# Source one-hots of 2048 columns written as two operations of 1024 columns

**Profile.** One profiled execution on the slowest core, in us unless ns is written; L12 is line 12 of the kernel. 1 busy time (PEld: TensorE's weight loads), 2 busy tenths in 40 slices (PEclk: granted clock), 3 DMA queues, 4 the chain that ended last, 5 costly groups with the idle time before them and its releaser, 6 DMA issues. The chain is left out here.

```text
span 5068.9 us, 93316 instructions
## 1 busy us (share of the span) xinstructions
PE 3592.5 (71%) x19488; PEld 1835.0 (36%) x19489; DVE 3380.0 (67%) x6936; ACT 1962.2 (39%) x3402; POOL 2345.8 (46%) x2369
## 2 busy tenths in 40 slices
PE   1788888998254344444456757748999999988887
PEld 0222222222243122222335434425555555543335
DVE  5777767766676677878882242247777777778882
ACT  1244556665122455555551011114555555640001
POOL 1777777750000777777750000017777777730000
PEclk9789999999555655666665878859999999999995
DMA  1111111110000211111113000013333333322220
GB/s 27 24 29 31 33 34 36 35 33 25 23 0 2 57 29 31 30 29 29 30 26 160 2 3 2 2 40 106 106 106 107 107 108 104 103 68 60 60 60 11
DMA packets 243567, 241.84 MB, mean 48 GB/s; under 512 B 114711, under 2 KB 183512, under 8 KB 242544
## 3 DMA queue, kind: packets, MB, share of 16 engines
q1 hardware_dynamic: 166736, 141.76, 9.4%
q0 software_dynamic: 75264, 77.62, 7.2%
q10 hardware_dynamic: 1440, 21.12, 1.0%
HBM read 180.20 MB, written 60.08 MB: 47 GB/s over the span
## 5 line engine op out<-in xcount | busy, mean ns | idle before, releaser
L546 POOL DMA_INDIRECT products_slots<-table,edges_src_i x784 | 741.8, 946 | 786.1 <-POOLq L84 547.4
L546 POOL DMA_INDIRECT flow_rows<-table,l_src_i x784 | 832.5, 1062 | 286.3 <-issue 250.0
L546 POOL DMA_INDIRECT l_G<-table,edges_src_i x784 | 763.7, 974 | 333.6 <-issue 238.6
L1147 PE MATMUL products_acc<-products_parts,products_oh 128*128 128x288 f16 x1952 | 443.4, 417 | 562.2 <-DVE products_oh L1074 562.2
L1777 PE MATMUL flow_acc<-flow_srcs,flow_hl 128*128 128x512 f16 x3136 | 701.4, 382 | 0.0
L1671 DVE TENSOR_SCALAR flow_srcs<-l_ids,l_src_f 128x2048 f16<-128x2048 f16 x784 | 533.1, 745 | 4.8 <-PE flow_acc L1777 0.3
L1147 PEld LDWEIGHTS products_acc<-products_parts,products_oh 128*128 x1952 | 267.0, 137 | 738.6 <-issue 603.4
L420 DVE TENSOR_SCALAR logit_offs<-early_cell,early_off 128x128 f16 x976 | 268.4, 275 | 327.2 <-PE logit_acc L508 207.1
L461 ACT ACTIVATE logit_r<-logit_z,logit_bias 128x512 f32<-128x512 f32 x392 | 247.6, 683 | 524.3 <-PE logit_z L492 524.3
L492 PE MATMUL logit_z<-logit_r,logit_w_edge 128*128 128x512 f32 x784 | 423.9, 667 | 11.5 <-issue 8.0
L1777 PEld LDWEIGHTS flow_acc<-flow_srcs,flow_hl 128*128 128x128 f16 x3136 | 300.4, 98 | 354.3 <-issue 9.8
(11 more groups left out here) (419 smaller groups left out, 5655.6 us busy)
## 6 DMA issues: line engine op xcount, KB each, us to landing
flow_dstb<-dst SPq DMA_DIRECT2D x98, 256.0 KB
hidden<-flow_hl SPq DMA_DIRECT2D x98, 256.0 KB
back_hl<-hidden SPq DMA_DIRECT2D x98, 256.0 KB, 2.6
counts<-logit_row SPq DMA_DIRECT2D x196, 100.0 KB
l_CT<-counts ACTq DMA_DIRECT2D x6, 3200.0 KB, 29.3
l_G<-table,edges_src_i POOLq DMA_INDIRECT x784, 2.4
products_slots<-table,edges_src_i POOLq DMA_INDIRECT x784, 2.3
flow_rows<-table,l_src_i POOLq DMA_INDIRECT x784
```

What stands on the lines that cost most here:

```text
L546: e.indirect_dma_start(place(u, j), None, table, bass.IndirectOffsetOnAxis(ap=g.src_i[:, c:c + 1].bitcast(U32), axis=0)).then_inc(landed(u ...
L1147: m = e.matmul(acc[:, ds(h, 1), q, 0:width].rearrange("p a f -> p (a f)"), oh[:, ds(h, 1), j, :].rearrange("p a n -> p (a n)"), parts[:, k ...
```

**Old kernel.**

| what | value |
|---|---|
| time, median of 3 runs | 5076.18 us |
| the profiled execution: time, span | 5070.91 us, 5068.9 us |
| source one-hots (L1671): first and last start | 3429.7 us, 4517.4 us |
| source one-hots: count, mean of one | 784, 745 ns |
| TensorE busy, 3900 to 4100 us | 192.85 of 200 us |
| VectorE busy, same stretch | 156.11 of 200 us |
| ScalarE busy, same stretch | 117.87 of 200 us |
| GpSimd busy, same stretch | 153.35 of 200 us |
| TensorE's granted clock, same stretch | 0.98 |
| VectorE's `pre` (L1678) waiting for gathered rows, 3700 to 4300 us | 101.2 us, 44 times |
| VectorE's `pre` waiting for TensorE's `ph`, same stretch | 9.8 us, 6 times |

**Task.**

```python
def _L3_gnn_ref(x, edge_index, edge_attr, Wf1, bf1, Wf2, bf2, Wn1, bn1, Wn2, bn2):
    past, future = (edge_index[0], edge_index[1])
    x_p = x[past]
    x_f = x[future]
    flow_fwd = jnp.concatenate([x_f, x_p, edge_attr], axis=1)
    flow_bwd = jnp.concatenate([x_p, x_f, edge_attr], axis=1)
    flow_total_in = jnp.concatenate([flow_fwd, flow_bwd], axis=0)
    flow_processed = _mlp(flow_total_in, Wf1, bf1, Wf2, bf2)
    dest = jnp.concatenate([future, past], axis=0)
    flow_total = jax.ops.segment_sum(flow_processed, dest, num_segments=x.shape[0])
    return _mlp(flow_total, Wn1, bn1, Wn2, bn2)
```

**Modification.** Each source one-hot is written by two comparisons, of columns 0 to 1023 and of 1024 to 2047, and the second one signals that the one-hot is there. The wait ahead of it, the buffers and the matmuls stay.

```diff
                     for j in range(JP):
                         c = tt * JP + j
                         e.wait_ge(s_sused, c + 1 + JP)
-                        e.tensor_scalar(srcs[:, j, :], g.ids16[:, 0:W1], g.src_f[:, ds(c, 1)], None, ALU.is_equal).then_inc(s_src, 1)
+                        for h in range(2):
+                            n = slice(h * W1 // 2, (h + 1) * W1 // 2)
+                            m = e.tensor_scalar(srcs[:, j, n], g.ids16[:, n], g.src_f[:, ds(c, 1)], None, ALU.is_equal)
+                        m.then_inc(s_src, 1)
```

**Forecast.** GpSimd's gathers were taken to pace the last layer's main loop; larger gather losses and longer exposure, less a smaller first-gather loss, net 0.5 to 0.6 us a step, times 98, some 54 us: 5130 us, range 5045 to 5175.

**Outcome.** Run time went up by 3.4%.

The changed kernel takes 5245.82 us (median of 4 runs, 5234.64 to 5247.85) against 5074.59 us before (4 runs, 5064.95 to 5076.59): 171 us more, a ratio of 1.0337 with a 95% interval of 1.0317 to 1.0357. The span of the profiled execution grew from 5068.9 to 5232.8 us.

What follows compares the result with a forecast made beforehand.

Steps and rivals of the forecast that it cites:

- GpSimd paces the loop: Last layer's main loop, 98 steps: GpSimd issues gathers almost without a pause, 0.30 us apart, and VectorE waits for rows.
- VectorE gets about 1.1 us a step more, and that alone is hidden: Source one-hots: sixteen short comparisons take about 6.4 us against 5.37, some 105 us in all, hidden by VectorE's waits.
- The forecast spacing of 0.40 us: Source one-hots: a 1024-column comparison takes 0.48 us, following ones overlap by some 0.08; three span only about 1.20 us.
- A gather beside the one-hots misses the third operation's end and comes every 1.60 us: Gathers beside one-hots: waiting for the fourth end loses 0.35 us instead of 0.08, for three or four gathers a step.
- A gather that starts in the stretch's first one-hot operation: First gather at each step's one-hots: claimed to lose about 0.2 us instead of 0.48.
- a gather which finds VectorE busy waits only until the end of the running operation, or the next: Gathers beside one-hots: delayed by about what the running operation had left, or to the fourth end, losing 0.35 us.
- the 1.1 us of longer exposure: Gathers beside VectorE's one-hots: 1.1 us more of each step exposes them to delay; counted within the net loss.
- The way to the other side: Gathers get in at twice as many gaps, losing 0.3 to 0.4 us less a step; about 5045 us; faster: chance 0.25.

**Why the prediction was right in direction and wrong in size.**

The forecast was 5130 us, in a range of 5045 to 5175; the kernel took 5246.

**The main cause.** The change makes GpSimd's row gathers slower. The same 784 gathers take 1005.4 us instead of 832.5, 172.9 us more, and the kernel takes 171 us more. With the gathers left out of both kernels the split costs only 21 us (5032.26 against 5011.32). And with only one operation of 1024 columns for each one-hot, so half the columns and no more operations than before, the gathers still grew, from 832.5 to 855.3 us, and the loop from 1087.1 to 1107.0 us: the short operations hold the gathers, not the amount of VectorE's work.

**GpSimd paces the loop: right.** From first to last gather the loop went from 1087.1 to 1257.1 us, GpSimd still goes from gather to gather with a pause of 0.30 us, and VectorE waits for rows.

**VectorE gets about 1.1 us a step more, and that alone is hidden: right.** The stretch of one-hots went from 5.37 to 6.41 us, and VectorE's waits for rows grew all the same, from 181.0 to 317.3 us. The forecast spacing of 0.40 us was 0.396 in the trace.

**A gather beside the one-hots misses the third operation's end and comes every 1.60 us: right in the number, for those that aren't held.** Inside the stretch gathers take 1.28 us, and with the pause come every 1.58 us, four spacings. That it is the third end which they miss isn't shown: with parts of 1536 and 512 columns, whose ends lie elsewhere, 1.28 us is the most frequent duration too. The 264 of them that last up to 1.6 us lose 84 us, where 384 lost 52 us before. A gather that starts in the stretch's first one-hot operation was forecast to lose less, 0.2 us instead of 0.48; it does lose less, most often 0.30 us (1.24 or 1.25 us, where it was 1.41 or 1.42).

**The step that failed: that a gather which finds VectorE busy waits only until the end of the running operation, or the next.** The forecast took 0.35 us as the most that one gather loses inside the stretch. Of the gathers that start there, 61 were longer than 1.6 us, up to 4.85, 55 of them ending 0.12 or 0.13 us after the last one-hot: 118 us, the largest part of the loss, and no such gather was in the trace before. With a one-column operation put in after every second one-hot, so that VectorE's run is broken, the longest gather fell to 2.33 us and the time by 39 us to 5207.06. This shows that the run of one operation behind the other is what held them. It isn't enough by itself, though: runs of 2048 columns before, and of 512 columns, were as unbroken and held no gather to their end.

The Trainium skill, SBUF — State Buffer, section "Who interferes with whom", says that a VectorE operation in a two-port mode and GpSimd share a pair of ports, and that whoever comes first has it for the whole instruction. The trace agrees that one of the two waits, but here the wait didn't end with the instruction: a gather of 3.26 us lay over about eight of them. The measurement decides. That the comparisons run in such a mode is not shown by a trace. The same page, section "A bandwidth-pool intuition that's wrong (but worth ruling out)", has a blocked transfer go on about 115 ns after the end of VectorE's operation. Here it is GpSimd's instruction that ends, 0.12 us after the end of the whole stretch.

**Smaller terms.** The sum left out that more gathers now start in the low-part operation behind the one-hots, 91 instead of 59, and lose 54 us there instead of 28. It named the 1.1 us of longer exposure but gave it no price: its other terms alone, 0.27 us more for each of three gathers less 0.28 us for the first, make 0.53 us a step, the low end of its net, and with four gathers 0.80. The exposure brought no more gathers into the one-hots: 325 start there in place of 384, as a held one fills the time of several.

Together: 32 us more for the ordinary gathers in the stretch, 118 for the held ones, 26 at the low-part operation, some 176 us, less 4 us at the destination masks. The forecast had a net of 54 us, all of it for what measured 32: the direction was forecast for a reason that holds, but that reason carries the smaller part of the loss.

**The way to the other side** (short operations 0.42 us apart or more, so that gathers get in more often) did not come about, since the spacing was 0.396 us. Shorter operations let gathers in freely only further down: with four operations of 512 columns no gather is held (949 ns in the mean), but VectorE then waits for the gathers (10.03 us for its stretch beside them, 8.49 without) and paces the loop, and the kernel takes 5371.55 us.

**What stays open.** Why one gather gets in after four short operations and another is held to the end isn't settled. It isn't the moment of the start: the 61 held ones started 0.10 to 0.12 us into an operation, and so did 168 that got in. Open is also why the roles turn between 1024 and 512 columns. Parts of 1536 and 512 columns were expected to free the gathers by at least 80 us; they freed 33 us (5213.0), with gathers of 1.28 and up to 4.71 us. So no rule from the spacing alone is shown.

**What to carry to other kernels.**

Where GpSimd issues the transfers that pace a loop, look at the duration of each transfer's instruction next to what VectorE runs at that moment: the excess over the undisturbed duration is the price, and cutting VectorE's operations into shorter ones may raise it. A run of fast f16 comparisons back to back can hold a gather for the whole run, so put other work between them rather than more of the same. Here a one-column addition after every second one-hot won back 39 of the 171 us; the long operations of the kernel before stayed the fastest of all complete variants measured. Price such a change from the longest hold that the new order makes possible, not only from the next operation's end.

**What the runs showed of the hardware.**

- A gather beside f16 comparisons of 2048 columns took 1.02 us, beside 1024 columns 1.28 us (and up to 4.85 where it was held), beside 512 columns 0.95 us, each the most frequent duration; undisturbed it takes 0.94. The relation to the operation's length isn't monotonic.
- Beside gathers, 32 comparisons of 512 columns were slowed from 8.49 to 10.03 us; 16 of 1024 columns were not slowed at all (6.41 and 6.42 us).
- Less VectorE work made the kernel slower: with half of each one-hot left out VectorE's one-hots fell from 533 to 327 us and the loop, from first to last gather, grew from 1087.1 to 1107.0 us (the whole kernel from 5067.13 us, the kernel before on the same chip, to 5101.47, of which zeroing the buffers ahead of the loop took VectorE 6.88).
- The low-part operation (scalar_tensor_tensor, two inputs) holds gathers too, 1.5 us in the mean instead of 0.95, while the f32 tensor_tensor that adds PSUM to the gathered rows hardly does (0.96 us in the mean).
